# An inversion spread over three steps of GpSimd for four, with its stores and loads in another order on the DMA queue

## The chip, the cores and the metric

The kernel runs on one core of a Trainium2 chip. The metric is the device time of one execution in microseconds (us). Engines are named as in the profile: PE (TensorE), PEld (its weight load), DVE (VectorE), ACT (ScalarE), POOL (GpSimd), SP (SyncE, whose queue issues the kernel's DMAs).

## The reference, cut to what matters

Two layers on x of shape 4 x 256 x 256 (batch, tokens, features), each with adaLN modulation, a mixer and a feed-forward part. The change is in the mixer of layer 0, a gated delta rule with 16 key heads and 2 value heads for each:

```python
def step(S, inp):
    q_t, k_t, v_t, a_t, b_t = inp
    S = S * a_t[..., None, None]
    err = jnp.einsum('bhkv,bhk->bhv', S, k_t)
    v_new = (v_t - err) * b_t[..., None]
    S = S + k_t[..., None] * v_new[..., None, :]
    o = jnp.einsum('bhkv,bhk->bhv', S, q_t)
    return (S, o)
```

Ahead of it stand the projection to q, k, v, z, a causal convolution of 4 taps with SiLU and l2 norms; behind it `o * silu(z)`, an RMS norm and the product with W_out.

## The kernel before, in words

The recurrence over 256 tokens is done in two chunks of 128. Within a chunk the new values solve a system with a unit lower triangular matrix. Its inverse is built in two stages: first the diagonal blocks of 32 x 32 are inverted on POOL, then small matmuls ("merges") put them together to 64 and to 128.

**Loops.** The main loop runs over 16 key heads `kh`; a head has four steps b = 0..3, one for each element of the batch. In a step PE, ACT, DVE and POOL each have a fixed program (`pe_step`, `act_step`, `dve_step`, `pool_step`), and semaphores alone tie them. Each engine works in its own order; who waits holds up all behind it on its engine. Work for later steps is mixed in: projections of q and k are 9 steps ahead, the gram matrices and the blocks `BP` 8 steps, v and z 3 steps. The output part of a step (`ogn`, transposes into `bOT`, `OTs`, product with W_out) is done one step late.

**The path of the inverse of head kh+1, while head kh runs:**

- `sp_blocks_in(kh+2, b)` stores the 32 x 32 diagonal blocks of batch element b to DRAM (`blk_in_scratch`, four DMAs), once DVE has written `BP` (L1097).
- `sp_blocks_turn(kh+2)` loads all 64 blocks, one on each partition, into `Dm`, a part of `DT` (L1104). It needs all four stores landed, and the inversion of head kh+1 finished.
- `pool_inverse(kh+1, lo, hi)` does rows lo to hi-1 of the 31 rows of the inversion in `Tn`; a row is a product (L1045) and a subtraction (L1048), each on a semaphore of the one before. Row 0 waits for the load of `Dm`. `SPLIT[b]` says which rows are done in step b.
- Behind the rows of each step stands `pool_ro` (L1021), which takes the sums of squares `ss` from ACT (L714) and gives the RMS scale `ro`. In step 0 `pool_vpow` (L1016) follows. `act_ogn` of the next step (L722) needs `ro`, and PE's transposes `pe_ot` (L466) need `ogn`.
- `pool_inverse_start` (memset L1034, select L1035) sets `Tn` to the identity at the end of step 3; it waits until `Tn` is stored and turned.
- `act_turn` (L739) transposes the inverse on ACT into `Tt`, in two halves, in steps 2 and 3, behind `OTs`. The second half waits for the last row.
- `sp_blocks_out` (L1115) stores `Tn` and `Tt` to DRAM, two DMAs each. `sp_blocks_read` loads them back as `U` (L1123, three DMAs) and `UT` (L1128, four DMAs), once the last solve of head kh has been read out (`y`).
- Step 0 of the next head begins the merges on PE: `pe_merge_diag` (L390, L391) waits for `U`, `pe_merge_32` (L400 to L402) for `UT`.

SP is one queue in order. A wait there holds all DMAs behind it. In step 3 its order before is: blocks of b = 3, `Tn` out, turn of kh+2, `Tt` out, reads of `U` and `UT`; then, in the next head, the blocks of b = 0 of the head after.

Of the kernel before, what the change touches and what calls it, by code (L numbers as in the profile page):

```python
# [27 lines left out]
NKH, R = 16, 2  # L28
# [4 lines left out]
BLK = 32  # L33
NBLK = P // BLK
HALF = P // 2
SLOTS = NC * NBLK * B * R
# [9 lines left out]
def build(nc, x_d, wqkvz_d, wba_d, convw_d, dtb_d, alog_d, nw_d, wout_d, wg_d, sg_d, wu_d, su_d, wd_d, sd_d,  # L46
# [4 lines left out]
    def sem(name):  # L51
        if name not in sems:
            sems[name] = outer.enter_context(nc.semaphore(name))
        return sems[name]

    def wait(eng, name, value):

        if isinstance(value, int) and value <= 0:
            return
        eng.wait_ge(sem(name), value)  # L60
# [12 lines left out]
    with outer:  # L73
        def sb(name, shape, dt=F32, ctx=outer):
# [8 lines left out]
        tinv_dr, ttin_dr = (nc.dram_tensor(name, [NBLK, B, NC, R, BLK, BLK], F32, kind="Internal").ap()  # L83
                            for name in ("tinv_scratch", "tinv_t_scratch"))
# [129 lines left out]
        with ExitStack() as s1:  # L214
# [29 lines left out]
            Dm, Tt = DT[0:SLOTS], DT[SLOTS:2 * SLOTS]  # L244
            Tn = sb("Tn", [SLOTS, BLK, BLK], ctx=s1)
# [775 lines left out]
                nc.gpsimd.tensor_tensor(ro[b % 2][:], ss[b % 2][:], mhalf[:, 0:4], ALU.pow).then_inc(sem("ro"), 1)  # L1021


            SPLIT = ((0, 14), (14, 18), (18, 25), (25, BLK - 1))

            def pool_step_done(ins, value):

# [21 lines left out]
                                   kh * NTS + 2 * j + 4)  # L1049

            def pool_step(kh, p, b):
                if kh + 1 < NKH:
                    pool_inverse(kh + 1, *SPLIT[b])
                if b == B - 1 and kh + 2 < NKH:
                    pool_inverse_start(kh + 2)
                pool_ro(kh, p, b)
                if b == 0 and kh + 1 < NKH:
                    pool_vpow(kh + 1, 1 - p)
# [44 lines left out]
                wait(nc.sync, "t_step", kh * NTS)  # L1103
                nc.sync.dma_start(Dm.rearrange("s j i -> s (j i)"), blkin_dr.rearrange("n b c h j i -> (n b c h) (j i)")).then_inc(sem("blk_in"), 16)  # L1104

            def sp_blocks_out(kh, i):

                dr, src = ((tinv_dr, Tn[:]), (ttin_dr, Tt))[i]
                if i == 0:
                    wait(nc.sync, "t_step", (kh + 1) * NTS)  # L1110
                else:
                    wait(nc.sync, "t_turned", 2 * (kh + 1))
                wait(nc.sync, f"t_in{i}", kh * (48, 64)[i])
                for g in range(2):
                    nc.sync.dma_start(dr[2 * g:2 * g + 2].rearrange("n b c h j i -> (n b c h) (j i)"),  # L1115
                                      src[g * SLOTS // 2:(g + 1) * SLOTS // 2].rearrange("s j i -> s (j i)")).then_inc(sem(f"t_out{i}"), 16)

            def sp_blocks_read(kh):
                wait(nc.sync, "y", at(kh, 0, 2))
# [13 lines left out]
            @block.sync  # L1133
            def _(sp):
                for l, c_d in enumerate((c0_d, c1_d)):
                    sp.dma_start(craw[:, l, :], c_d).then_inc(sem("c_in"), 16)
                wmod_src = [w_d.rearrange("(k p) n -> p k n", p=P) for w_d in (wmod0_d, wmod1_d)]
                sp.dma_start(wmod[:, 0, :, 0:2 * D], wmod_src[0][:, :, 0:2 * D]).then_inc(sem("wmod_in0"), 16)

                def load_x(b):  # L1140
                    sp.dma_start(x[:, NC * b:NC * (b + 1), :], x_d[b].rearrange("(c p) d -> p c d", p=P)).then_inc(sem(f"x_in{b}"), 16)

                for b in range(2):
                    load_x(b)
                sp_load_qk(0)
                for b in range(2, B):
                    load_x(b)
                sp.dma_start(wba, wba_d.rearrange("(k p) n -> p k n", p=P)).then_inc(sem("wba_in"), 16)
                sp.dma_start(dtb, dtb_d.rearrange("(o h) -> o h", o=1).broadcast_to([P, NVH])).then_inc(sem("wba_in"), 16)
                sp.dma_start(alog, alog_d.rearrange("(o h) -> o h", o=1).broadcast_to([P, NVH])).then_inc(sem("wba_in"), 16)  # L1150
                sp.dma_start(nw[:], nw_d.rearrange("(p o) -> p o", o=1)).then_inc(sem("nw_in"), 16)
                sp_load_vz(0)
                for k in range(KC):
                    sp.dma_start(wmod[:, 0, k, 2 * D:MODS * D], wmod_src[0][:, k, 2 * D:MODS * D]).then_inc(sem("wmod_in1"), 16)
                sp.dma_start(wmod[:, 1], wmod_src[1]).then_inc(sem("wmod_in1"), 16)
                sp_load_qk(1)
                sp_load_wo(0)
                sp.wait_ge(sem("alpha_t"), 2)
                sp.dma_start(alpha_dr, alpT).then_inc(sem("alpha_out"), 16)
                sp_load_alb(1)  # L1160
                sp_load_vz(1)
                for b in range(B):
                    sp_blocks_in(0, b)
                sp_blocks_turn(0)
                sp_load_qk(2)
                sp_load_alb(2)
                for b in range(B - 1):
                    sp_blocks_in(1, b)
                sp_blocks_out(0, 0)
                sp_blocks_out(0, 1)  # L1170
                sp.wait_ge(sem("zero"), 2)
                sp_blocks_read(0)
                sp_blocks_in(1, B - 1)
                sp_load_qk(3)
                sp_blocks_turn(1)

                def load_ffn():
                    sp.wait_ge(sem("qk_mm"), NG)
                    sp.wait_ge(sem("wqk_split"), NKH)
                    sp.wait_ge(sem("scan"), 4 * NG)  # L1180
                    for i, (w_d, s_d) in enumerate(((wg_d, sg_d), (wu_d, su_d))):
                        sp.dma_start(wraw[i][:, 0:HT - 1, :], w_d[0:(HT - 1) * P, :].rearrange("(m p) d -> p m d", p=P)).then_inc(sem("ffn_w_in"), 16)
                        sp.dma_start(wraw[i][0:HREM, HT - 1, :], w_d[(HT - 1) * P:HID, :]).then_inc(sem("ffn_w_in"), 16)
                        sp.dma_start(wsc[:, i, 0:HT - 1], s_d[0:(HT - 1) * P].rearrange("(m p) -> p m", p=P), allow_slow_non_contiguous=True).then_inc(sem("ffn_w_in"), 16)
                        sp.dma_start(wsc[0:HREM, i, HT - 1:HT], s_d[(HT - 1) * P:HID].rearrange("(p o) -> p o", o=1)).then_inc(sem("ffn_w_in"), 16)
                    sp.dma_start(draw, wd_d.rearrange("(m p) d -> p m d", p=P)).then_inc(sem("ffn_w_in"), 16)
                    sp.dma_start(wsc[:, 2, 0:KC], sd_d.rearrange("(m p) -> p m", p=P), allow_slow_non_contiguous=True).then_inc(sem("ffn_w_in"), 16)
                    for b in range(B):
                        load_x(b)

                for kh in range(NKH - 1):
                    ahead = kh + 2 < NKH
                    if ahead:
                        sp_blocks_in(kh + 2, 0)
                    if kh + 3 < NKH:
                        sp_load_alb(kh + 3)
                    if ahead:
                        sp_load_vz(kh + 2)
                    sp_load_wo(kh + 1)
                    if kh == 1:  # L1200
                        sp.wait_ge(sem("gates"), 1)
                        for n in range(4):
                            for k in range(KC):
                                sp.dma_start(gate_dr[n, :, k * P:(k + 1) * P].rearrange("b p -> p b"), gcol[:, n, k * B:(k + 1) * B],
                                             allow_slow_non_contiguous=True).then_inc(sem("gate_out"), 16)
                    if kh == NKH - 2:
                        load_ffn()
                    if ahead:
                        sp_blocks_in(kh + 2, 1)
                        sp_blocks_in(kh + 2, 2)  # L1210
                    if kh + 4 < NKH:
                        sp_load_qk(kh + 4)
                    if ahead:
                        sp_blocks_in(kh + 2, B - 1)
                    sp_blocks_out(kh + 1, 0)
                    if ahead:
                        sp_blocks_turn(kh + 2)
                    sp_blocks_out(kh + 1, 1)
                    sp_blocks_read(kh + 1)
                sp.wait_ge(sem("gate_out"), 16 * 8)  # L1220
                sp.wait_ge(sem("z_mm"), NG)
                for n in range(4):
                    sp.dma_start(gates[:, n // 2, n % 2].rearrange("p b d -> p (b d)"),
                                 gate_dr[n:n + 1].rearrange("o b d -> o (b d)").broadcast_to([P, B * D])).then_inc(sem(f"gate_in{n // 2}"), 16)
                sp.wait_ge(sem("o"), at(NKH - 1, 0, 2))
                for i, w_d in enumerate((wq1_d, wk1_d, wv1_d, wo1_d)):
                    sp.dma_start(wn1[:, i], w_d.rearrange("(m p) d -> p m d", p=P)).then_inc(sem("w1_in"), 16)
# [808 lines left out]
```

## Time and profile before

| | |
|---|---|
| three runs | 1216.18, 1217.59, 1220.92 us (median 1217.59) |
| profiled execution | 1216.18 us, span of the core 1214.5 us |
| busy share of the span | PE 93%, PEld 81%, DVE 74%, ACT 68%, POOL 60% |
| mean granted TensorE clock | 0.968 |
| DMA | 72.8 MB in 140868 packets, 16 engines 23% busy on the main queue |

The span reaches from the first to the last instruction on the core. Up to about 147 us runs a prologue with head 0's first step; heads 0 to 15 then follow to 1020 us, and the feed-forward part of layer 0 and layer 1 to the end. A granted clock of 1.00 is 2.4 GHz, 0.50 is 1.2 GHz.

### The profile page before, as it was taken

What the parts mean: (1) busy time and instruction counts of PE and PEld (TensorE: products, weight loads), DVE (VectorE), ACT (ScalarE), POOL (GpSimd) and SP (SyncE); (2) the same over time, 40 slices, a digit from 0 to 9 for tenths busy, and PEclk for the clock granted to TensorE, in tenths of its full rate; (3) what the DMA queues carried; (4) which work ended last, traced back from release to release, by engine and by line L of the source; (5) the groups of instructions that cost most, each with busy time, mean ns of one, the idle gap of its engine ahead of it and who ended that gap; (6) DMA issues with size and microseconds to landing.
All of it is one profiled execution on the core that took longest, in us unless ns stands there. A gap on an engine that the chain in (4) does not pass through costs nothing. (4 is left out here: it accounts for less than half of the span.)

```text
span 1214.5 us, 30101 instructions
## 1 busy us (share of the span) xinstructions
PE 1125.3 (93%) x10744; PEld 980.4 (81%) x10744; DVE 903.9 (74%) x2304; ACT 824.7 (68%) x2225; POOL 724.4 (60%) x1187
## 2 busy tenths in 40 slices
PE   7795799999999999999999999999998798998975
PEld 6685688888888888988888888888887787776654
DVE  6878587988888897989897898888792525328764
ACT  6333577777777777777777777877775665219983
POOL 3274677787878776877778787777676702114211
PEclk9778899999999999999999999999998989999998
DMA  5211315522231313141322313131215130002000
GB/s 185 64 57 29 94 39 82 56 69 58 65 92 41 82 41 82 41 106 45 82 55 67 62 62 92 40 82 32 48 34 158 27 112 1 1 6 70 2 19 18
DMA packets 140868, 72.80 MB, mean 60 GB/s; under 512 B 114184, under 2 KB 130064, under 8 KB 138800
## 3 DMA queue, kind: packets, MB, share of 16 engines
q1 hardware_dynamic: 140720, 70.88, 23.4%
q8 instruction: 86, 1.41, 0.5%
q14 instruction: 62, 0.51, 0.2%
HBM read 57.06 MB, written 13.78 MB: 58 GB/s over the span
## 5 line engine op out<-in xcount | busy, mean ns | idle before, releaser
L1048 POOL TENSOR_TENSOR Tn<-Tn,tmp 64x31 f32<-64x31 f32 (+15 forms) x496 | 275.8, 556 | 38.9
L1045 POOL TENSOR_TENSOR tmp<-DT,Tn 64x31 f32<-64x31 f32 (+15 forms) x496 | 244.7, 493 | 51.0 <-DMA DT<-blk_in_scratch 17.0
L855 DVE SCALAR_TENSOR_TENSOR cv<-bank,cw,cv 128x255 f32<-128x255 f32 (+2 forms) x384 | 155.0, 472 | 74.0 <-ACT cv L653 73.9
L855 DVE SCALAR_TENSOR_TENSOR cqk<-bank,cw,cqk 128x255 f32<-128x255 f32 (+2 forms) x384 | 155.2, 473 | 26.2 <-ACT cqk L653 26.2
L1021 POOL TENSOR_TENSOR ro<-ss,mhalf 128x4 f32<-128x4 f32 x64 | 71.9, 1124 | 139.2 <-issue 90.6
L915 DVE SCALAR_TENSOR_TENSOR BP<-bank,cj,E 128x512 f32<-128x512 f32 (+1 forms) x256 | 140.4, 611 | 2.4 <-DVE cj L900 0.2
L476 PE MATMUL bank<-wo,OTs 128*128 128x256 f32 x512 | 125.2, 388 | 0.0
L476 PEld LDWEIGHTS bank<-wo,OTs 128*128 128x128 f32 x512 | 94.1, 194 | 11.6 <-issue 0.5
L455 PE MATMUL bank<-Y,BP 128*128 128x128 f32 x512 | 95.7, 290 | 2.3 <-issue 0.5
L686 ACT ACTIVATE Y<-bank 128x256 f32<-128x256 f32 x128 | 48.9, 382 | 72.0 <-PE bank L442 70.4
L722 ACT ACTIVATE ogn<-og,ro 128x128 f32<-128x128 f32 x256 | 81.7, 395 | 22.7 <-POOL ro L1021 22.6
L314 PE MATMUL bank<-hh,wqk_hi 128*128 128x256 f32 x256 | 81.0, 316 | 12.6 <-DVE wqk_lo L874 9.3
L714 ACT ACTIVATE junk<-og 128x129 f32<-128x129 f32 x256 | 79.5, 310 | 17.0 <-issue 4.8
L344 PE MATMUL bank<-hh,wvz_hi 128*128 128x256 f32 x256 | 80.5, 314 | 4.8 <-ACT hT L667 4.8
L455 PEld LDWEIGHTS bank<-Y,BP 128*128 128x128 f32 x512 | 73.0, 193 | 14.3 <-ACT Y L686 13.7
L354 PE MATMUL bank<-wvz_hi,hh 128*128 128x256 f32 x256 | 82.6, 323 | 1.5
L927 DVE SCALAR_TENSOR_TENSOR og<-bank,vsc,hT 128x256 f32<-128x256 f32 x128 | 55.5, 475 | 32.6 <-PE bank L457 32.6
L314 PE MATMUL bank<-hh,wqk_lo 128*128 128x256 f32 x256 | 75.2, 294 | 0.0
L314 PE MATMUL bank<-hl,wqk_hi 128*128 128x256 f32 x256 | 75.0, 293 | 0.0
L324 PE MATMUL bank<-sqk 128*128 128x512 f32 x128 | 67.9, 612 | 6.3 <-DVE BP L915 4.9
L344 PE MATMUL bank<-hl,wvz_hi 128*128 128x256 f32 x256 | 73.4, 287 | 0.0
L344 PE MATMUL bank<-hh,wvz_lo 128*128 128x256 f32 x256 | 73.4, 287 | 0.0
(209 smaller groups left out, 3292.9 us busy)
## 6 DMA issues: line engine op xcount, KB each, us to landing
rvz<-in_L_attn_W_qkvz SPq DMA_DIRECT2D x16, 512.0 KB, 3.6
x<-alpha_scratch SPq DMA_DIRECT2D x8, 1024.0 KB, 5.0
alb<-alpha_scratch SPq DMA_DIRECT2D x7, 1024.0 KB, 5.9
rqk<-in_L_attn_W_qkvz SPq DMA_DIRECT2D x16, 256.0 KB, 2.6
wo<-in_L_attn_W_out SPq DMA_DIRECT2D x16, 256.0 KB, 3.8
blk_in_scratch<-BP SPq DMA_DIRECT2D x256, 16.0 KB, 1.5
DT<-blk_in_scratch SPq DMA_DIRECT2D x16, 256.0 KB, 3.4
tinv_scratch<-Tn SPq DMA_DIRECT2D x32, 128.0 KB, 2.1
```

The costliest lines, as they stand in the source:

```text
L314: last = nc.tensor.matmul(bQK[:, t * T:(t + 1) * T], wqk[p][w][:, k, t * DK:(t + 1) * DK], h[:, k, b * T:(b + 1) * T], start=(k + n == 0), ...
L344: last = nc.tensor.matmul(bV[:, t * T:(t + 1) * T], wvz[p][w][:, k, t * DK:(t + 1) * DK], h[:, k, b * T:(b + 1) * T], start=(k + n == 0), ...
L354: last = nc.tensor.matmul(bZ[:, c * 256:(c + 1) * 256], h[:, k, b * T + c * P:b * T + (c + 1) * P], wvz[p][w][:, k, R * DK:2 * R * DK], st ...
L455: last = nc.tensor.matmul(o, block_of(kh, b, h, 0, 0, c), Y[:, 0, h, :], start=True, stop=(c == 0))
L476: last = nc.tensor.matmul(bF[:, c * D:(c + 1) * D], OTs[:, h, c, :], wo[p][:, h, :], start=(h == 0), stop=(h == R - 1))
L714: nc.scalar.activation(junk[:], og[b % 2][:, c, h, :], ACT.Square, accum_out=ss[b % 2][:, n:n + 1]).then_inc(sem("ss"), 1)
L722: nc.scalar.activation(ogn[:, c, h, :], og[b % 2][:, c, h, 0:DK], ACT.Copy, scale=ro[b % 2][:, n:n + 1]).then_inc(sem("ogn"), 1)
L855: nc.vector.scalar_tensor_tensor(d, bk[:, t * T:(t + 1) * T - s], cw[p][:, first + t, TAPS - 1 - s:TAPS - s], d, ALU.mult, ALU.add).then_i ...
L915: nc.vector.scalar_tensor_tensor(dst, g, cj[i][:, c, h:h + 1], e, ALU.mult, ALU.mult).then_inc(sem("bp"), 1)
L1021: nc.gpsimd.tensor_tensor(ro[b % 2][:], ss[b % 2][:], mhalf[:, 0:4], ALU.pow).then_inc(sem("ro"), 1)
L1045: pool_step_done(nc.gpsimd.tensor_tensor(t, Dm[:, j, j + 1:BLK].unsqueeze(2).broadcast_to([SLOTS, r, c]), Tn[:, j, 0:c].unsqueeze(1).broad ...
L1048: pool_step_done(nc.gpsimd.tensor_tensor(Tn[:, j + 1:BLK, 0:c], Tn[:, j + 1:BLK, 0:c], t, ALU.subtract), kh * NTS + 2 * j + 4)
```

## The change

The rows of an inversion are spread over the steps in another way, three parts for four. `sp_blocks_out` becomes one function again that stores `Tn` and then `Tt`. On SP's queue in step 3 the order becomes: `Tn` out, `Tt` out, blocks of b = 3, reads of `U` and `UT`, turn of kh+2. The prologue's order of DMAs stays as it was.

```diff
-            SPLIT = ((0, 14), (14, 18), (18, 25), (25, BLK - 1))
+            SPLIT = ((0, 16), (16, 21), (21, BLK - 1))
...
             def pool_step(kh, p, b):
-                if kh + 1 < NKH:
+                if b < len(SPLIT) and kh + 1 < NKH:
                     pool_inverse(kh + 1, *SPLIT[b])
...
-            def sp_blocks_out(kh, i):
-
-                dr, src = ((tinv_dr, Tn[:]), (ttin_dr, Tt))[i]
-                if i == 0:
-                    wait(nc.sync, "t_step", (kh + 1) * NTS)
-                else:
-                    wait(nc.sync, "t_turned", 2 * (kh + 1))
-                wait(nc.sync, f"t_in{i}", kh * (48, 64)[i])
-                for g in range(2):
-                    nc.sync.dma_start(...)
+            def sp_blocks_out(kh):
+
+                wait(nc.sync, "t_step", (kh + 1) * NTS)
+                for i, (dr, src) in enumerate(((tinv_dr, Tn[:]), (ttin_dr, Tt))):
+                    if i == 1:
+                        wait(nc.sync, "t_turned", 2 * (kh + 1))
+                    wait(nc.sync, f"t_in{i}", kh * (48, 64)[i])
+                    for g in range(2):
+                        nc.sync.dma_start(...)
...
-                sp_blocks_out(0, 0)
-                sp_blocks_out(0, 1)
+                sp_blocks_out(0)
...
                     if kh + 4 < NKH:
                         sp_load_qk(kh + 4)
+                    sp_blocks_out(kh + 1)
                     if ahead:
                         sp_blocks_in(kh + 2, B - 1)
-                    sp_blocks_out(kh + 1, 0)
+                    sp_blocks_read(kh + 1)
                     if ahead:
                         sp_blocks_turn(kh + 2)
-                    sp_blocks_out(kh + 1, 1)
-                    sp_blocks_read(kh + 1)
```

## Rows read from the trace of the kernel before

**Rows 1.** The page's first part: busy us, share of the span, instructions.
```profile
PE 1125.3 (93%) x10744; PEld 980.4 (81%) x10744; DVE 903.9 (74%) x2304; ACT 824.7 (68%) x2225; POOL 724.4 (60%) x1187
```

**Rows 2.** Waits from 180 to 915 us: total us, times, longest.
```profile
POOL Tn L1034 <- DMA tinv_scratch<-Tn: 40.3, 14, 3.7
...
PE bank L466 <- ACT ogn L722: 2.8, 13, 0.2
```

**Rows 3.** SP's queue in step 3 of head 4: start, us, instruction.
```profile
401.68 1.75 SPq L1097 DMA_DIRECT2D blk_in_scratch<-BP  x4
403.57 0.80 SPq L1115 DMA_DIRECT2D tinv_scratch<-Tn  x2
404.68 0.45 SPq L1104 DMA_DIRECT2D DT<-blk_in_scratch  x1
405.91 1.37 SPq L1115 DMA_DIRECT2D tinv_t_scratch<-DT  x2
407.38 1.49 SPq L1123 DMA_DIRECT2D U<-tinv_scratch  x3
409.17 1.90 SPq L1128 DMA_DIRECT2D UT<-tinv_t_scratch  x4
```

**Rows 4.** POOL's timeline from there into step 1 of head 5.
```profile
409.59 1.01 POOL L1021 TENSOR_TENSOR ro<-ss,mhalf 128x4 f32<-128x4 f32 x1 [1.01 <-POOL Tn L1035]
410.58 0.23 POOL L1045 TENSOR_TENSOR tmp<-DT,Tn 64x31 f32<-64x31 f32 x1
...
430.56 1.01 POOL L1021 TENSOR_TENSOR ro<-ss,mhalf 128x4 f32<-128x4 f32 x1 [3.47 <-issue]
...
434.40 0.62 POOL L1045 TENSOR_TENSOR tmp<-DT,Tn 64x255 f32<-64x255 f32 x1
...
437.35 0.63 POOL L1045 TENSOR_TENSOR tmp<-DT,Tn 64x255 f32<-64x255 f32 x1
```

**Rows 5.** ACT's timeline: second half turns of heads 4 and 14, scalings in head 5.
```profile
404.78 1.10 ACT L739 ACTIVATE DT<-Tn 64x512 f32<-64x512 f32 x1
...
433.06 1.27 ACT L722 ACTIVATE ogn<-og,ro 128x128 f32<-128x128 f32 x4
...
444.12 1.27 ACT L722 ACTIVATE ogn<-og,ro 128x128 f32<-128x128 f32 x4
...
965.83 1.12 ACT L739 ACTIVATE DT<-Tn 64x512 f32<-64x512 f32 x1 [1.68 <-POOL Tn L1048]
```

**Rows 6.** PE's timeline in head 5, steps 0 to 2.
```profile
413.14 0.21 PE L390 MATMUL bank<-U,BP 32*32 32x32 f32 x1
...
434.39 0.66 PE L466 MATMUL bank<-eye,ogn 128*128 128x128 f32 x4 [0.21 <-ACT ogn L722]
...
440.12 1.02 PE L324 MATMUL bank<-sqk 128*128 128x512 f32 x2
```

**Rows 7.** The last turn of the prologue, POOL's row behind it, all turns' issue to landing.
```profile
127.67 0.45 SPq L1104 DMA_DIRECT2D DT<-blk_in_scratch  x1
...
131.29 0.32 POOL L1045 TENSOR_TENSOR tmp<-DT,Tn 64x31 f32<-64x31 f32 x1 [10.85 <-DMA DT<-blk_in_scratch]
...
DMA to landing us min/median/max: 3.2/3.4/3.8
```

**Rows 8.** PE behind stops; stretches with busy PE, PEld, DVE, ACT, POOL, clock, DMA share, GB/s.
```profile
150.11 1.12 PE L466 MATMUL bank<-eye,ogn 128*128 128x128 f32 x4 [6.52 <-ACT ogn L722]
...
158.39 1.02 PE L324 MATMUL bank<-sqk 128*128 128x512 f32 x2
...
150.11:153.00 2.89, 2.89 (x14) 2.89 (x15) 2.19 (x6) 1.55 (x5) 2.76 (x3) 0.50 0.00 0
936.68:941.00 4.32, 2.47 (x19) 2.27 (x20) 1.58 (x3) 3.95 (x16) 2.70 (x2) 1.00 0.58 181
915.04:930.00 14.96, 13.39 (x234) 11.61 (x235) 3.12 (x7) 6.49 (x14) 12.99 (x27) 0.66 0.34 79
969.67:980.00 10.33, 8.33 (x183) 7.58 (x184) 0.42 (x2) 5.69 (x16) 1.01 (x1) 0.67 0.28 44
```

More of the change, by code:

```diff
@@ L1104, in sp_blocks_turn @@
                 nc.sync.dma_start(Dm.rearrange("s j i -> s (j i)"), blkin_dr.rearrange("n b c h j i -> (n b c h) (j i)")).then_inc(sem("blk_in"), 16)
-            def sp_blocks_out(kh, i):
-                dr, src = ((tinv_dr, Tn[:]), (ttin_dr, Tt))[i]
-                if i == 0:
-                    wait(nc.sync, "t_step", (kh + 1) * NTS)
-                else:
-                    wait(nc.sync, "t_turned", 2 * (kh + 1))
-                wait(nc.sync, f"t_in{i}", kh * (48, 64)[i])
-                for g in range(2):
-                    nc.sync.dma_start(dr[2 * g:2 * g + 2].rearrange("n b c h j i -> (n b c h) (j i)"),
-                                      src[g * SLOTS // 2:(g + 1) * SLOTS // 2].rearrange("s j i -> s (j i)")).then_inc(sem(f"t_out{i}"), 16)
+            def sp_blocks_out(kh):
[5 more added lines that the diff above has]
+                    for g in range(2):
+                        nc.sync.dma_start(dr[2 * g:2 * g + 2].rearrange("n b c h j i -> (n b c h) (j i)"),
+                                          src[g * SLOTS // 2:(g + 1) * SLOTS // 2].rearrange("s j i -> s (j i)")).then_inc(sem(f"t_out{i}"), 16)
             def sp_blocks_read(kh):
```

## The prediction

> **What bounds the kernel now.** I read the page first: PE is busy 93% of the span, VectorE, the next engine, 74% [rows 1], so a wait that reaches PE costs its full length and work elsewhere is free until it makes PE wait. The page's chain of waits runs only through the last attention stage, which the change does not touch, so I went to the waits of the steady stretch, 180 to 915 us. The longest wait of PE by an engine is for `ogn` at the turning matmul L466: 13 times, 2.8 us in total, at most 0.2 us [rows 2]. PE gets there just as the data is ready: nothing to win, and no slack. POOL's memset L1034 does wait 40.3 us for the block copies [rows 2], but behind it comes only `ro` of step 3, which waits for ScalarE's sums anyway (POOL is done with it and idle for 1.01 us before `ro` at 409.59 [rows 4]). That idle time costs nothing, so removing it gives nothing.
>
> The head shown in all timelines (head 5) stands for 13 alike, heads 1 to 13, about 56 us apart ((965.83 - 404.78)/10, ScalarE's half turns of heads 14 and 4 [rows 5]). Its order: SP stores the fourth block (401.68), stores the inverse (403.57), loads the next head's blocks into `DT` (404.68, the "turn"), stores the transposed inverse (405.91), reads U and UT (407.38, 409.17) [rows 3]. POOL starts the next inversion at 410.58, when the load has long landed, ends its 14 rows 3.47 us before `ro` of step 0 at 430.56, so at 427.09 [rows 4]. ScalarE uses this `ro` at 433.06 [rows 5], and PE transposes the outcome at 434.39, after 0.21 us of waiting [rows 6]. From the end of `ro` (430.56 + 1.01) to its use lie 1.49 us. So the slack of POOL in step 0 is 3.47 + 1.49, about 5.0 us.
>
> **The change, part by part.** *The split.* Step 0 gets 16 rows for 14. Rows 14 and 15 take 437.35 - 434.40 = 2.95 us [rows 4]. Step 1 gets five rows for four, step 2 ten for seven, step 3 none. POOL's total work is the same.
>
> *The stores.* The inverse is complete in step 2, so its store goes out earlier, before step 3. The transposed one cannot: it waits for ScalarE's second half turn, behind `OTs` of step 3 in ScalarE's order. That ends at 404.78 + 1.10 = 405.88, and the store followed at 405.91 [rows 3, 5]. It is not POOL that holds it. SP now stands at this wait, and the fourth block's four stores, done before at 401.68, queue behind it.
>
> *The turn behind the reads.* Issues on SP, counted from 405.9: the two transposed stores 0.9 (0.80 for the like pair at 403.57; 1.47 to the next issue in this head), four block stores 1.8, three U reads 1.6, four UT reads 2.0, each row's duration with about 0.1 between [rows 3]. That makes 6.3: the turn is issued at 412.2 instead of 404.68. From its issue to the first row that waited for it were 131.29 - 127.67 = 3.6 us in the prologue, the issue-to-landing times being 3.2 to 3.8 [rows 7]. So the first row starts at 415.8 for 410.58, 5.2 us late. The turn also waits for the fourth block's stores to land; they are issued by 408.6, and 3.6 us for a much larger copy says that they are down by then.
>
> *Sum in step 0.* 415.8 + 16.5 (14 rows, 410.58 to 427.09) + 2.95 = 435.3; `ro` with its gap 1.1: 436.4. ScalarE wants it at 433.06: **3.4 us late**. Check by slack: 5.2 + 2.95 - 5.0 is 3.2, the same within the gaps. Behind ScalarE's `ogn` stand the taps of v, Y and OTs in order, and PE stands at L466 with `R`, `o`, `f` and z behind it, so all of it moves. Nothing fills the hole; the next head has the same, because the turn is tied to ScalarE's step 3, which moved with everything. Bounds: 3.0 with the landing at 3.2; 4.4 with 1.47 for the stores, a landing of 3.8 beside the reads and a slow `ro`.
>
> *Step 1.* `ro` to 436.4, the power of the scales 2.8 (the gap up to 434.40 [rows 4]), five rows at about 1.45: 446.5, `ro` 447.7. The use in step 2 stood at 444.12 [rows 5]; 3.4 later it falls at 447.5, and later still if the clock falls as below: 0 to 0.3 us more. Step 2's ten rows, at 1.45 at most, end by 463; ScalarE's next half turn comes a head period behind 404.78, beyond 460 + 3.4: free.
>
> *U and UT.* U's last issue comes near 409.7 (405.9 + 0.9 + 1.8 + 1.1). Even with the landing of the larger turn, 3.2 us, it is there at 412.9; PE needs it at 413.14 [rows 6]. Free, but the margin is thin.
>
> *The clock.* Each stop of PE would now be 3.4 + 0.2. In this trace one of 1.85 us (936.68 to 941.00 less 2.47 busy) was followed by full clock, 1.00. One of 6.52 us was followed by 0.50, the lower level of 1.2 GHz, and stretches that begin with stops of 2.00 and 1.57 us have a mean of 0.67 and 0.66, so part of them ran at that level too (there the first work is 32x32 matmuls) [rows 8]. So I expect the clock to fall at nearly every one. Price: from L466 to the next step's gram matmul were 440.12 - 434.39 = 5.73 us at full clock [rows 6], and 158.39 - 150.11 = 8.28 after the 6.52 stop, mostly at half [rows 8]. So 0 to 2.5 us per stop; I take 1.8, nearer the upper end, since the stop is well over 2.00 but shorter than 6.52. The Trainium skill (TensorE: Matmul & The Clock Gate, section What's actually happening) says that for modelling the ramp penalty is less than 1% of a typical kernel's span; by that the clock would cost at most about 12 us here, not 23, and the time would be about 1275. No row here shows repeated short stops.
>
> *Heads 0, 14 and 15.* In head 0 PE already waits for this `ro`, those 6.52 us [rows 8], behind a turn that the change leaves in place: the two rows are bare, +2.95. In head 14 the same lateness reaches steps that have no Q/K work: +3 to +4. Against it, ScalarE's half turn waited 1.68 us for POOL's last row there [rows 5], and PE then stopped 2.00 us at the matmuls that need U and ran partly at half clock [rows 8]; with the inverse early, this goes: -3 to -4. Net 0.
>
> **Sum:** 13 x (3.4 + 1.8) + 2.95 = 70.5 us. The profiled execution took 1216.18 us, 1.4 below the median of its runs and 1.7 above its span: 1216.2 + 70.5 = **1287 us**.
>
> **Rivals.** *B, late, but the clock holds* (25%). A stop of 1.85 us held it [rows 8], and here ordinary large matmuls stand ahead of each stop and behind it, not 32x32 ones. Then 13 x (3.4 + 0.3) + 2.95 = 51: 1267; with the lower bound of 3.0, 1258.
> *C, more than counted* (10%): the turn lands behind seven reads later than in the prologue, or U slips past its margin of some tenths: 13 x (4.4 + 2.5) + 2.95, with 3 from head 14, 96: 1312.
> *D, hidden* (5%): the turn would have to land by 410.6 + 5.0 - 2.95 = 412.7, that is be issued by 409.1; the seven reads alone stand 3.6 us in front of it after ScalarE's 405.9. It needs the reads and stores to issue at half their durations. 1217 to 1220.
> *E, faster* (3%): the mechanism is the early store at the last head: PE's 2.00 us stop and the clock behind it (0.33 of 10.33 us, 3.4 at most), and the like stop of 1.57 us a head earlier with 0.34 of 14.96 us, 5.1 at most [rows 8]: 12 together, three quarters of it likely, 1207. It decides only if the slack of 5.0 in step 0 also holds, that is if the turn is issued by 409.1.
> That the split does nothing is no rival of its own: it is the part of 2.95 in the sum, and without it 5.2 against the slack of 5.0 would leave almost nothing.
>
> **How the numbers follow.** A 57%, B 25%, C 10%, D 5%, E 3%. The point is A's. The range runs from B's lower end to most of the way to C: 1256 to 1306. 0.5% is 6 us, about what a measurement can tell from no change: slower 92% (A, B, C), same 5% (D), faster 3% (E).
>
> **What would show it.** In the trace after: SP's turn issue 6 to 7 us behind the end of ScalarE's half turn, behind the UT reads; POOL waiting for "DMA DT<-blk_in_scratch" in every head, about 4 to 5 us; 16 rows ahead of `ro` without idle time before it; "ACT ogn <- POOL ro" and "PE L466 <- ACT ogn" at 3.4 to 3.8 us in heads 1 to 13; the memset's wait for the store gone; the granted clock under 1.00 once a head; heads 61 to 62 us apart. The forecast is wrong if the turn lands before POOL is free, if heads are 56 us apart, or if the clock stays at 1.00 (then B).

## The result and the profile after

| | before | after |
|---|---|---|
| median of four runs each, us | 1218.59 (1216.18 to 1220.92) | 1309.91 (1307.82 to 1312.2) |
| ratio, with its 95% interval | | 1.075 [1.0718, 1.0783] |
| profiled execution (span), us | 1216.18 (1214.5) | 1315.33 (1313.6) |
| mean granted TensorE clock | 0.968 | 0.934 |

The change costs 91.3 us by the medians. The forecast was 70.5, that is 1287 in a range up to 1306: the direction and the chain of waits came out, the size was 20.8 us short. (1309.91 lies 22.9 above 1287, since the forecast started from the profiled 1216.2.) The two profiled executions lie 99.1 us apart; after's lies 5.4 above its median and before's 2.4 below.

After's first part of the page, beside [rows 1]. VectorE and POOL do the same instructions in 7.1 and 18.2 us more:

```profile
PE 1157.3 (88%) x10744; PEld 1011.2 (77%) x10744; DVE 911.0 (69%) x2304; ACT 827.4 (63%) x2225; POOL 742.6 (57%) x1187
```

The waits of the steady stretch, 180 to 1000 us (total us, times, longest), beside [rows 2]. The third, the fifth and the last line are one chain: POOL's first row waits for the turn, ScalarE's `ogn` for POOL's `ro`, PE for `ogn`. The first line is the old memset's wait in new dress: it no longer waits for the store but for the half turn, and still costs nothing.

```profile
POOL Tn L1034 <- ACT DT L739: 94.6, 13, 7.9
DVE cv L855 <- ACT cv L653: 83.6, 26, 5.1
POOL tmp L1045 <- DMA DT<-blk_in_scratch: 75.8, 13, 6.8
ACT Y L686 <- PE bank L442: 72.8, 66, 2.0
ACT ogn L722 <- POOL ro L1021: 69.8, 26, 5.9
...
PE bank L466 <- ACT ogn L722: 64.7, 13, 6.2
```

SP's queue in step 3 of head 4 (start, us, instruction), which answers to [rows 3]. All of it now stands behind ScalarE's half turn, and the turn is last, at 443.59:

```profile
436.45 1.40 SPq L1114 DMA_DIRECT2D tinv_t_scratch<-DT  x2
437.94 1.81 SPq L1097 DMA_DIRECT2D blk_in_scratch<-BP  x4
439.85 1.44 SPq L1122 DMA_DIRECT2D U<-tinv_scratch  x3
441.34 2.08 SPq L1127 DMA_DIRECT2D UT<-tinv_t_scratch  x4
443.59 0.45 SPq L1104 DMA_DIRECT2D DT<-blk_in_scratch  x1
```

ScalarE there, beside [rows 5]: the half turn ends at 436.42, and `ogn` of the next head's step 0 waited 5.36 us for `ro`.

```profile
435.32 1.10 ACT L739 ACTIVATE DT<-Tn 64x512 f32<-64x512 f32 x1
...
469.06 1.28 ACT L722 ACTIVATE ogn<-og,ro 128x128 f32<-128x128 f32 x4 [5.36 <-POOL ro L1021]
```

POOL, beside [rows 4]: idle up to 447.31, then 16 rows without a gap to `ro` at 468.02. One row stands out: a product of 1.46 us and its subtraction of 1.04, where the ones around take 0.6 and 0.65. Such a row stands in each of the 13 heads, in nine of them with the subtraction as the longer of the two, at 1.50 to 1.57.

```profile
447.31 0.23 POOL L1045 TENSOR_TENSOR tmp<-DT,Tn 64x31 f32<-64x31 f32 x1 [6.17 <-DMA DT<-blk_in_scratch]
...
458.84 0.63 POOL L1048 TENSOR_TENSOR Tn<-Tn,tmp 64x231 f32<-64x231 f32 x1
459.55 1.46 POOL L1045 TENSOR_TENSOR tmp<-DT,Tn 64x240 f32<-64x240 f32 x1
461.08 1.04 POOL L1048 TENSOR_TENSOR Tn<-Tn,tmp 64x240 f32<-64x240 f32 x1
462.20 0.62 POOL L1045 TENSOR_TENSOR tmp<-DT,Tn 64x247 f32<-64x247 f32 x1
...
468.02 1.01 POOL L1021 TENSOR_TENSOR ro<-ss,mhalf 128x4 f32<-128x4 f32 x1
```

VectorE at that moment works on the low parts of two weights, a subtraction with two inputs each:

```profile
459.16 1.40 DVE L878 TENSOR_TENSOR wvz_lo<-rvz,wvz_hi 128x1024 fp32r<-128x1024 f32 x1
460.48 1.08 DVE L874 TENSOR_TENSOR wqk_lo<-rqk,wqk_hi 128x512 fp32r<-128x512 f32 x1
```

The same two in the kernel before, where both fell into the 3.47 us in which POOL had nothing to do, 427.09 to 430.56 [rows 4]:

```profile
428.62 1.22 DVE L878 TENSOR_TENSOR wvz_lo<-rvz,wvz_hi 128x1024 fp32r<-128x1024 f32 x1
429.76 0.68 DVE L874 TENSOR_TENSOR wqk_lo<-rqk,wqk_hi 128x512 fp32r<-128x512 f32 x1
```

PE in head 5, beside [rows 6], and three stretches from its stop on (length, busy PE, PEld, DVE, ACT, POOL, clock, DMA share, GB/s), beside [rows 8]. After the stop PE runs at the lower level, 1.2 GHz, for most of the first two stretches, and needs 478.34 - 470.39 = 7.95 us to the gram matmul for 5.73 before:

```profile
470.39 1.12 PE L466 MATMUL bank<-eye,ogn 128*128 128x128 f32 x4 [5.69 <-ACT ogn L722]
...
478.34 1.02 PE L324 MATMUL bank<-sqk 128*128 128x512 f32 x2
```

```profile
470.39:473.00 2.61, 2.61 (x12) 2.61 (x13) 1.91 (x5) 1.27 (x4) 2.53 (x3) 0.50 0.00 0
473.00:476.00 3.00, 3.00 (x14) 2.79 (x13) 1.40 (x4) 2.47 (x7) 2.69 (x5) 0.56 0.02 5
476.00:479.00 3.00, 3.00 (x19) 2.60 (x19) 1.89 (x3) 1.64 (x7) 2.69 (x5) 1.00 0.00 0
```

**Where the 99.1 us lie.** I aligned the traces at the end of ScalarE's second half turn. It lies at 180.33 before and 184.10 after in step 3 of head 0, and at 910.65 and 1005.72 in step 3 of head 13. So 3.8 us come ahead of head 1, 91.3 us in heads 1 to 13 (13 times 7.02), and the last 4.0 behind head 13's half turn.

### The profile page after: what moved, and what is told of

Read it like the earlier page. It is cut to its first block and busy times, and to the rows that moved or that the text cites. A ratio compares the mean times of both kernels' runs of the same rounds, so it can differ in the third digit from the quotient of the medians.

```text
span 1313.6 us, 30101 instructions
## 1 busy us (share of the span) xinstructions
PE 1157.3 (88%) x10744; PEld 1011.2 (77%) x10744; DVE 911.0 (69%) x2304; ACT 827.4 (63%) x2225; POOL 742.6 (57%) x1187
## 3 DMA queue, kind: packets, MB, share of 16 engines
q8 instruction: 86, 1.41, 0.5%
## 5 line engine op out<-in xcount | busy, mean ns | idle before, releaser
L1045 POOL TENSOR_TENSOR tmp<-DT,Tn 64x31 f32<-64x31 f32 (+15 forms) x496 | 256.1, 516 | 134.7 <-DMA DT<-blk_in_scratch 99.4
L1048 POOL TENSOR_TENSOR Tn<-Tn,tmp 64x31 f32<-64x31 f32 (+15 forms) x496 | 286.0, 577 | 38.9
L476 PE MATMUL bank<-wo,OTs 128*128 128x256 f32 x512 | 130.2, 400 | 0.1
L466 PE MATMUL bank<-eye,ogn 128*128 128x128 f32 x256 | 46.2, 310 | 78.7 <-ACT ogn L722 78.5
L476 PEld LDWEIGHTS bank<-wo,OTs 128*128 128x128 f32 x512 | 98.1, 202 | 14.2 <-issue 1.8
L1021 POOL TENSOR_TENSOR ro<-ss,mhalf 128x4 f32<-128x4 f32 x64 | 67.8, 1060 | 69.8 <-ACT junk L714 41.9
L455 PE MATMUL bank<-Y,BP 128*128 128x128 f32 x512 | 102.8, 315 | 1.5 <-ACT Y L686 0.2
L466 PEld LDWEIGHTS bank<-eye,ogn 128*128 128x128 f32 x256 | 32.9, 157 | 83.0 <-ACT ogn L722 82.8
L714 ACT ACTIVATE junk<-og 128x129 f32<-128x129 f32 x256 | 79.6, 311 | 20.2 <-issue 8.3
L455 PEld LDWEIGHTS bank<-Y,BP 128*128 128x128 f32 x512 | 83.2, 220 | 10.9 <-ACT Y L686 10.9
L354 PE MATMUL bank<-wvz_hi,hh 128*128 128x256 f32 x256 | 82.5, 322 | 1.8
L1034 POOL MEMSET Tn<- 64x1024 f32 x16 | 15.1, 944 | 114.7 <-ACT DT L739 114.7
```

Of the source, the lines that this page charges most:

```text
L354: last = nc.tensor.matmul(bZ[:, c * 256:(c + 1) * 256], h[:, k, b * T + c * P:b * T + (c + 1) * P], wvz[p][w][:, k, R * DK:2 * R * DK], st ...
L455: last = nc.tensor.matmul(o, block_of(kh, b, h, 0, 0, c), Y[:, 0, h, :], start=True, stop=(c == 0))
L466: last = nc.tensor.transpose(bOT[:, n * P:(n + 1) * P], ogn[:, c, h, :], ident)
L476: last = nc.tensor.matmul(bF[:, c * D:(c + 1) * D], OTs[:, h, c, :], wo[p][:, h, :], start=(h == 0), stop=(h == R - 1))
L714: nc.scalar.activation(junk[:], og[b % 2][:, c, h, :], ACT.Square, accum_out=ss[b % 2][:, n:n + 1]).then_inc(sem("ss"), 1)
L1045: pool_step_done(nc.gpsimd.tensor_tensor(t, Dm[:, j, j + 1:BLK].unsqueeze(2).broadcast_to([SLOTS, r, c]), Tn[:, j, 0:c].unsqueeze(1).broad ...
```

## The experiments

Each kernel of the table was read like after: means over the same 13 heads, in us. "`ogn`" is the start of ScalarE's scaling of step 0, "late" is that less before's 27.24. "To gram" is the time from L466 to the next gram matmul L324, less before's 5.73 (5.73 or 5.74 in every head there).

| kernel | turn issued | first row | first row to `ro` | `ogn` | late | to gram | sum | period less 56.18 |
|---|---|---|---|---|---|---|---|---|
| before | -1.09 | 4.80 | 19.93 (3.47 idle) | 27.24 | | | | |
| after | 6.92 | 10.57 | 20.80 | 32.41 | 5.17 | 1.87 | 7.04 | 7.02 |
| split_only | -1.35 | 4.72 | 20.78 | 27.24 | 0.00 | 0.27 | 0.27 | 0.58 |
| order_only | 6.97 | 10.60 | 17.82 | 29.57 | 2.33 | 0.44 | 2.77 | 2.85 |
| blocks_first | 5.11 | 8.76 | 20.88 | 30.68 | 3.44 | 1.14 | 4.58 | 4.70 |
| filler | 6.96 | 10.57 | 20.87 | 32.48 | 5.24 | 0.21 | 5.45 | 5.95 |
| short_split_dve | 6.92 | 10.54 | 19.70 | 31.28 | 4.04 | 1.61 | 5.65 | 5.70 |
| late_balanced | 7.12 | 10.84 | 14.88 | 27.39 | 0.15 | 0.25 | 0.40 | 1.07 |

"Turn issued", "first row" and "`ogn`" count from the end of ScalarE's second half turn. The two terms "late" and "to gram" give the added period within 0.13 us where the lateness is over 2 us; the exception is filler.

"To gram" is a price of the clock only where the clock fell. In after it is: the granted clock of these 13 stretches was 0.64 to 0.79, and PE waits for nothing in them. In split_only and late_balanced the clock was 1.00 in all 13, and their 0.27 and 0.25 are small waits of PE, the largest of 0.16 to 0.34 us for VectorE's taps (`cv`) at L354.

Each kernel was measured beside the kernel before, whose median was 1216.58 or 1219.85 us there and 1218.59 beside after. A difference to after's median is uncertain by about that much, so the means per head in the table are the firmer figures.

### One part of the change at a time

split_only: the kernel before with the new split.

```diff
-            SPLIT = ((0, 14), (14, 18), (18, 25), (25, BLK - 1))
+            SPLIT = ((0, 16), (16, 21), (21, BLK - 1))
```

> The kernel before with the new rows per step (16, 5, 10, none) and the old order on SP's queue. Theory A (the late turn and the two more rows share one slack of 5.0 us in step 0, and only together exceed it): the first row still starts 4.7 us behind ScalarE's half turn, two rows cost 2.95 and less than 1.3 more beside VectorE, which fits into the 5.0; heads stay 56.2 us apart, head 0 pays 3 to 4 and heads 14 and 15 give 4 to 5 back: within 5 us of before. Rival S (the split alone makes the loss): heads near 63 us apart, about 1300.

order_only: the changed kernel with the old split.

```diff
-            SPLIT = ((0, 16), (16, 21), (21, BLK - 1))
+            SPLIT = ((0, 14), (14, 18), (18, 25), (25, BLK - 1))
```

> The changed kernel with the old rows per step (14, 4, 7, 6) and the new order on SP. Theory A: the first row starts 10.5 us behind the half turn as in the changed kernel, 14 rows take 16.5 to 17.5, so the scale is some 2 us late and PE stops about 2 us a head, with 0 to 2 us of clock: heads 58 to 60 us apart, 1243 to 1270. Rival O (the order alone makes the whole loss): about 1310. Rival S: about 1218.

Measured: split_only 1222.54 us beside 1216.58 for before, ratio 1.0057 [1.0031, 1.0083]; order_only 1257.06 us beside the same, 1.034 [1.0312, 1.0368]. So the parts alone cost 6.0 and 40.5 us, and together 91.3: the remaining 45 us come of both drawing on one slack, and of the longer stops costing more clock (1.87 us a head for 0.44). In split_only the two added rows end in POOL's old idle time and `ogn` is not late at all. Its 6 us are a little over what I gave it; head 1 took 61.33 us for 56.63, with one stop of PE of 3.1 us (below).

Its trace holds the cause of my error as well. POOL's last row of step 0 in head 5 now runs beside VectorE's two subtractions, and takes 1.48 and 1.07 us where the row ahead, of nearly the same size, takes 0.62 and 0.67:

```profile
435.47 0.62 POOL L1045 TENSOR_TENSOR tmp<-DT,Tn 64x255 f32<-64x255 f32 x1
436.17 0.67 POOL L1048 TENSOR_TENSOR Tn<-Tn,tmp 64x255 f32<-64x255 f32 x1
436.91 1.48 POOL L1045 TENSOR_TENSOR tmp<-DT,Tn 64x256 f32<-64x256 f32 x1
438.48 1.07 POOL L1048 TENSOR_TENSOR Tn<-Tn,tmp 64x256 f32<-64x256 f32 x1
```

In order_only 14 rows took 17.82 us, for 19.93 - 3.47 = 16.46 before. There too the rows moved onto the subtractions. I had written that 5.2 us against a slack of 5.0 "would leave almost nothing"; it left 2.33.

This kernel also shows PE's clock behind stops of middle length (head 5's and head 6's L466 and L324). Behind 2.85 us the way to the gram matmul is 7.06 us, behind 2.27 it is 5.73. Among its 13 heads the way was 7.06 to 7.10 us behind four stops, of 2.28, 2.85, 2.96 and 3.29 us, once 6.10 behind 0.21 (at a clock of 1.00), and 5.73 or 5.74 behind the other eight, of up to 2.73.

```profile
447.13 0.66 PE L466 MATMUL bank<-eye,ogn 128*128 128x128 f32 x4 [2.85 <-ACT ogn L722]
...
454.19 1.02 PE L324 MATMUL bank<-sqk 128*128 128x512 f32 x2
...
506.77 0.66 PE L466 MATMUL bank<-eye,ogn 128*128 128x128 f32 x4 [2.27 <-ACT ogn L722]
...
512.50 1.02 PE L324 MATMUL bank<-sqk 128*128 128x512 f32 x2
```

### The turn's place in the queue

blocks_first: the fourth block's stores go out ahead of the wait for the half turn, as before, so that four issues fewer stand in front of the turn.

```diff
-                    sp_blocks_out(kh + 1)
                     if ahead:
                         sp_blocks_in(kh + 2, B - 1)
+                    sp_blocks_out(kh + 1)
                     sp_blocks_read(kh + 1)
```

> The changed kernel, but the four stores of the fourth block go back ahead of the stores of the inverse; reads and turn stay as in the change. Theory A (every us that the turn stands later on the queue is a us of PE's stop): the turn is issued 1.8 us earlier, at +4.7 to +5.0 behind the half turn, the stop falls from 5.0 to about 3.1 us a head, 13 x 1.9 = 25 us less than the changed kernel, and some clock less: 1278 to 1288. Rival M (the time from turn to first row is set by landing behind the reads, not by issue): under 10 us less than the changed kernel.

Measured: 1279.38 us beside 1216.58, ratio 1.0518 [1.0479, 1.0557]. The turn is issued 1.81 us earlier (6.92 to 5.11), the length of the four stores, and `ogn` is 1.73 earlier. Hardly anything else moved, so the lateness comes down the queue one for one. The period fell by 2.32, since the shorter stops cost less clock too. Four issues fewer in front of the turn are 30.5 us of the 91.3.

### The clock

filler: PE multiplies something while it waits, so that it does not stop for long. The 30 added matmuls per head write a bank that the real transposes overwrite; the wait for the solve's `vs` was moved ahead of them. They stand in heads 1 to 13, where the expectation has 2 to 14.

```diff
-                wait(nc.tensor, "ogn", at(kh, b, 4, 4))
+                if b == 0 and 1 <= kh < NKH - 2:
+                    for _ in range(30):
+                        nc.tensor.matmul(bOT[:, 0:T], hh[:, 0, 0:P], hh[:, 0, 0:T], start=True, stop=True)
+                wait(nc.tensor, "ogn", at(kh, b, 4, 4))
```

> The changed kernel with 30 matmuls of no use (128x128 by 256 columns, results overwritten) on PE ahead of its wait for the scaled output in step 1 of heads 2 to 14, about 3.6 us of work in a stop of 5.0. Their results are not used. Theory K (the fall of the granted clock behind each stop is worth about 2 us a head): the stop shrinks to about 1.4 us, the granted clock stays at 1.00 in the steps, heads come to 61 us apart, 25 to 30 us less than the changed kernel: about 1282. Rival N (the clock costs nothing, the loss per head is all lateness of the scale): same as the changed kernel, 1310, or slower where the filler is longer than a stop.

Measured: 1296.42 us, ratio 1.066 [1.0632, 1.0688], so 13.5 us less than after, about half of what I expected. The cause shows in the same head as above. L324 follows L466 after 471.28 - 465.55 = 5.73 us, as before:

```profile
465.55 0.66 PE L469 MATMUL bank<-eye,ogn 128*128 128x128 f32 x4 [2.34 <-ACT ogn L725]
471.28 1.02 PE L324 MATMUL bank<-sqk 128*128 128x512 f32 x2
```

The stretch 500 to 600 us ran at a clock of 0.96 in after, and PE was busy 89.34 us of it:

```profile
500.00:600.00 100.00, 89.34 (x974) 79.99 (x974) 75.98 (x172) 68.17 (x175) 71.23 (x110) 0.96 0.27 68
```

In filler the same stretch ran at 1.00:

```profile
500.00:600.00 100.00, 95.72 (x1053) 86.25 (x1053) 77.89 (x171) 67.70 (x174) 74.09 (x116) 1.00 0.24 62
```

Over the 13 heads the way to the gram matmul shrank from 5.73 + 1.87 to 5.73 + 0.21, so 1.66 us a head came back at that place (two heads, behind stops of 1.99 and 2.66 us, still took 7.11 and 7.08). The period shrank by 1.07 only. A part of the rest is a wait that after does not have (waits of PE, 180 to 1000 us): the v projections at L354 stand for VectorE's taps, which start behind `ogn` on ScalarE and are as late as before. That is 5.8/13 = 0.45 us a head.

```profile
PE bank L469 <- ACT ogn L725: 23.4, 14, 2.7
PE bank L354 <- DVE cv L858: 5.8, 11, 0.9
```

So the low clock takes 1.87 us a head where it stands, and some 0.5 of that runs beside another wait: taking the clock's part alone away returns 1.1.

### VectorE beside POOL

short_split_dve: the two subtractions do one column in place of 128x1024 and 128x512 elements, for the weights of head 3 and head 5 on. These are made ahead, so both subtractions are short from head 2 on. The low parts of these weights are then stale, which leaves out that part of the product's precision; PE's work is the same.

```diff
-                nc.vector.tensor_tensor(wqk[p][1][:], rqk[:], wqk[p][0][:].bitcast(F32), ALU.subtract).then_inc(sem("wqk_split"), 1)
+                n = slice(0, 2 * DK if kh < 5 else 1)
+                nc.vector.tensor_tensor(wqk[p][1][:, :, n], rqk[:, :, n], wqk[p][0][:, :, n].bitcast(F32), ALU.subtract).then_inc(sem("wqk_split"), 1)
...
```

> The changed kernel, but VectorE's two subtractions that make the low parts of the weights (L878 and L874, about 1.9 us at the end of step 0) take one column for all, from head 3 or 5 on: the low parts of the products are stale there. Theory V (POOL's rows of step 0, shifted by 6 us, now run beside these two and are stretched by them by about 1.0 to 1.3 us): POOL's 16 rows take about 19.8 us for 20.8, the stop of PE shrinks by about 1 us a head, 10 to 16 us less than the changed kernel: about 1297. Rival L (the rows are longer for another reason, such as the DMA traffic or the semaphores, or the missing 23 us lie in the clock): same as the changed kernel, 1310 within 3.

Measured: 1289.08 us beside 1219.85, ratio 1.0578 [1.0533, 1.0624]: 20.8 us below after, more than the 10 to 16 I expected. POOL's timeline in the same head: the row of 240 elements now takes 0.62 and 0.69 us, for 1.46 and 1.04 in after, and the way from the first row to `ro` is 463.99 - 444.43 = 19.56 for 20.71.

```profile
444.43 0.23 POOL L1047 TENSOR_TENSOR tmp<-DT,Tn 64x31 f32<-64x31 f32 x1 [5.77 <-DMA DT<-blk_in_scratch]
...
456.68 0.62 POOL L1047 TENSOR_TENSOR tmp<-DT,Tn 64x240 f32<-64x240 f32 x1
457.38 0.69 POOL L1050 TENSOR_TENSOR Tn<-Tn,tmp 64x240 f32<-64x240 f32 x1
...
463.99 1.01 POOL L1023 TENSOR_TENSOR ro<-ss,mhalf 128x4 f32<-128x4 f32 x1
```

VectorE there: 0.15 and 0.45 us in place of 1.40 and 1.08.

```profile
456.69 0.15 DVE L880 TENSOR_TENSOR wvz_lo<-rvz,wvz_hi 128x2 fp32r<-128x2 f32 x1
456.88 0.45 DVE L875 TENSOR_TENSOR wqk_lo<-rqk,wqk_hi 128x2 fp32r<-128x2 f32 x1
```

Per head the lateness fell by 1.13 and the clock term by 0.26, the period by 1.32, which makes 17 us. The profiled executions are 20.2 us apart, and the rest, 3.6 us, lies behind head 13's half turn, a stretch that differs by up to 9 us between the kernels of this study. In the twelve heads that the edit reaches, the way from the first row to `ro` fell from 20.79 to 19.61 us, beside the 19.5 of the prediction. So the collision costs 1.1 us per head of time on the path, averaged over the 13, and with the clock behind it 1.3.

### The late turn with fewer rows in front

late_balanced: the order of the change, with two rows fewer in step 0 than before.

```diff
-            SPLIT = ((0, 16), (16, 21), (21, BLK - 1))
+            SPLIT = ((0, 12), (12, 17), (17, 25), (25, BLK - 1))
```

> The changed kernel with the rows spread as 12, 5, 8 and 6 over the four steps; the turn stays behind the reads. Theory A (what counts is that POOL reaches each step's scale in time, and the late turn only takes 5.8 us of its idle time): the scale of step 0 is in time again, those of steps 2 and 3 some tenths late, heads 56.2 to 57.5 us apart, 1216 to 1236. Rival T (the late turn itself costs PE, by U, UT or the DMA traffic, whatever POOL has to do): near order_only, 1250 or more.

Measured: 1231.79 us beside 1219.85, ratio 1.012 [1.0083, 1.0158]. `ogn` is 0.15 us late, and PE's wait for it is back at 3.4 us in all (PE's waits, 180 to 921 us). So with the late turn in place, the split decides whether it costs 12 us or 91. The other 12 us are small new waits: PE's waits come to 13.2 us here, for 3.6 in the same heads before (180 to 911 us). They are for `cv` and for `UT`, whose reads are also late, and in head 1 there are stops of 1.8 us at L400 and of 1.9 at L455. That gives 9.6 of the 13.9 us (13 times 1.07) a place; for the other 4.3 I have none.

```profile
PE bank L466 <- ACT ogn L722: 3.4, 13, 0.6
PE bank L354 <- DVE cv L855: 2.6, 6, 0.7
PE bank L400 <- DMA UT<-tinv_t_scratch: 2.3, 3, 0.8
```

### A version that beats both

If rows in step 0 are what PE waits for, head 0, whose PE stood 6.52 us at L466 [rows 8], wants fewer of them; and the stop ahead of head 15 wants the inverse of the last head earlier. fitted_ends does both and leaves heads 1 to 12 alone. In head 13 the turn goes last, behind the reads.

```diff
-            SPLIT = ((0, 14), (14, 18), (18, 25), (25, BLK - 1))
+            SPLIT = {0: ((0, 11), (11, 15), (15, 23), (23, BLK - 1)),
+                     NKH - 3: ((0, 15), (15, 20), (20, 29), (29, BLK - 1)),
+                     NKH - 2: ((0, 16), (16, 21), (21, 29), (29, BLK - 1))}
...
-                    pool_inverse(kh + 1, *SPLIT[b])
+                    pool_inverse(kh + 1, *SPLIT.get(kh, ((0, 14), (14, 18), (18, 25), (25, BLK - 1)))[b])
...
+                    late = kh == NKH - 3
+                    if late:
+                        sp_blocks_out(kh + 1, 0)
                     if ahead:
                         sp_blocks_in(kh + 2, B - 1)
-                    sp_blocks_out(kh + 1, 0)
-                    if ahead:
+                    if not late:
+                        sp_blocks_out(kh + 1, 0)
+                    if ahead and not late:
                         sp_blocks_turn(kh + 2)
                     sp_blocks_out(kh + 1, 1)
                     sp_blocks_read(kh + 1)
+                    if late:
+                        sp_blocks_turn(kh + 2)
```

> The kernel before, heads 1 to 12 untouched. In head 0 the rows are 11, 4, 8, 8; in head 13 they are 15, 5, 9, 2 with the inverse stored ahead of the last blocks and the turn behind the reads; in head 14 they are 16, 5, 8, 2. Theory A: PE's stop in head 0 falls from 6.5 to about 2 us, the stops for U at the start of heads 14 and 15 (1.57 and 2.00 us) nearly go, with part of the clock behind them: 8 to 13 us less than before, 1204 to 1210. Rival N (the work that fills these stops is late anyway by other waits): within 3 us of before.

Measured: 1213.53 us beside 1219.85, ratio 0.9966 [0.9944, 0.9987], less than I expected. PE's timeline shows why: the stop in head 0 fell to 1.39 us, but in head 14, where 16 rows met the late turn, PE stood 6.89 us. It is the mechanism of the change itself, which I had walked into again. The stops of 1.57 and 2.00 us for `U` ahead of heads 14 and 15 are gone, as expected. The profiled execution also has a stop of 3.7 us in head 1, behind the wait named "remote" of the last section.

```profile
145.98 0.66 PE L466 MATMUL bank<-eye,ogn 128*128 128x128 f32 x4 [1.39 <-ACT ogn L722]
...
940.93 1.11 PE L466 MATMUL bank<-eye,ogn 128*128 128x128 f32 x4 [6.89 <-ACT ogn L722]
```

fitted_turn_early puts the turn of head 13 back ahead of the transposed store and the reads.

```diff
-                    if ahead and not late:
+                    if ahead:
                         sp_blocks_turn(kh + 2)
                     sp_blocks_out(kh + 1, 1)
                     sp_blocks_read(kh + 1)
-                    if late:
-                        sp_blocks_turn(kh + 2)
```

> As fitted_ends, but the last turn (for head 15) goes back ahead of the store of the transposed inverse: in head 13 SP's order is inverse out, last blocks, turn, transposed out, reads. In fitted_ends the reads gained 1.5 us there and PE then stopped 6.9 us for the scale of head 14's step 0, whose first row had started 8.65 us behind the half turn. Theory A: the first row now starts near 5, the scale is ready with ScalarE's sums, the stop of 6.9 us shrinks by 3 to 4 us: 3 us less than fitted_ends, 1208 to 1212. Rival N (the stop is made by the sums, not by the rows): as fitted_ends within 1 us.

Measured: 1210.27 us beside 1217.95, ratio 0.9937 [0.9907, 0.9967]. The 6.89 us stop is gone, as this row shows; a stop of 1.5 us at the first merge of head 14 is back. It is the fastest kernel of this study, 7.7 us (0.6%) under the kernel before.

```profile
938.39 1.05 PE L466 MATMUL bank<-eye,ogn 128*128 128x128 f32 x4
```

## Why the prediction missed, step by step

- **Nothing to win at the memset, no slack at L466.** Held: the memset still waits, now for the half turn, and PE takes the lateness in full (sum and period in the table).
- **The turn's issue at +6.3.** It came at +6.92 in the mean. The queue is the one foretold. In five heads the turn was issued at 6.53 to 6.57, 0.2 us over the sum; in the others single issues took longer, so that it came as late as 8.06. In the head shown this was a transposed store, 1.40 us for the pair for the 0.9 that I had taken from the like pair, though their own row in [rows 3] had 1.37; in head 8 it was a block store of 1.53. The bound of 4.4 held such a case, and I did not choose it. Cost 0.6 us a head, 8 us in all.
- **Landing 3.6.** 3.65.
- **The rows, 16.5 + 2.95 = 19.5. This is the term that failed:** 20.80, which is 1.3 us a head and 17 us in all. I took durations of 14 rows where they stood and moved them by five us, without asking what else runs there. The idle 3.47 us in front of `ro` were the time in which VectorE's subtractions ran freely; rows moved there collide with them. split_only shows the stretched row alone, short_split_dve takes the collision away and gets 1.1 of the 1.3 back. Its 1289.08 us lie inside the range.
- **Lateness 3.4.** 5.17: 0.6 from the queue and 1.3 from the rows, less 0.1 that the sum had rounded up. Over 13 heads this is 23 us, more than the whole miss of 20.8.
- **The clock, 1.8 a head.** 1.87 at the place where I priced it, and every one of the 13 ways to the gram matmul was longer (6.78 to 8.26 us for 5.73). Rival B, that it holds, is out. The Trainium skill (TensorE: Matmul & The Clock Gate, section What's actually happening) puts the ramp penalty, for modelling, at less than 1% of a typical span; the prediction worked out 12 us from it. Here filler's 13.5 us are 1.0% of 1310, and 13 x 1.87 = 24 us at the place are 1.9%; the measurement at the place is above the page's figure, for a kernel that stops once a head.
- **Step 1 and the U reads free.** Held: PE waited in all 3.7 us at the merges L400 and L402 over 13 heads, and for `ogn` 13 times, once a head.
- **Head 0, +2.95.** PE's stop there grew from 6.52 to 9.50 us, by 2.98; the way from POOL's first row to `ro` grew by 3.07. The 3.8 us ahead of head 1 are these 3.07 and two things the sum did not hold. The first row of POOL in this trace started at 133.49 for 131.29 [rows 7], behind a turn that the change leaves in place, and I read these 2.2 us as the execution's own. The way to the gram matmul behind the stop took 6.78 us for 8.28, which gives 1.5 back.
- **Heads 14 and 15, net 0.** The early inverse took away the stop of 2.00 us ahead of head 15 [rows 8], and a late `ogn` put one of 2.7 into head 14, as foretold. At 260 us behind head 13's half turn, well into the last attention stage, the same matmul (on the transposed probabilities) starts at 1170.46 before and 1265.71 after: 95.25 us apart, for 95.07 at that half turn. So the 4.0 us come behind that. The two stretches of before from there on:

```profile
1170.65:1190.65 20.00, 15.23 (x159) 10.61 (x157) 11.18 (x58) 16.85 (x66) 2.01 (x3) 1.00 0.05 15
1190.65:1210.65 20.00, 12.60 (x78) 8.91 (x78) 7.88 (x22) 5.23 (x14) 4.77 (x7) 0.83 0.04 14
```

The same two of after, at a lower clock in both. I read the 4.0 as this execution's, since the time behind head 13's half turn lay between 300.1 and 309.1 us in the kernels of this study (303.8 before, 307.9 after); that was not tested by itself.

```profile
1265.72:1285.72 20.00, 16.18 (x154) 11.43 (x154) 9.71 (x55) 15.20 (x60) 2.02 (x3) 0.91 0.05 15
1285.72:1305.72 20.00, 12.56 (x77) 8.46 (x75) 9.37 (x25) 7.17 (x21) 4.78 (x7) 0.73 0.04 14
```

- **The sum.** 13 x (5.17 + 1.87) = 91.5, plus 2.95 for head 0: 94.5, for 70.5 forecast and 91.3 between the medians. Rival C reached 1312, close to the result, by the bounds of the queue and the clock; a slower row was in neither. The range ended at 1306 because I had let part of C out of it.

## What to carry to other kernels

A duration read in one place holds there: before moving work of POOL, look at what VectorE does at the new place, and ask what the idle time that you are about to fill was good for. Two edits that draw on one slack are to be priced together (here 6 and 40 us apart, 91 together), and a queue behind a late wait costs its issues one by one. Spread the rows in front of a deadline so that they fit behind the load they wait for: with 12 rows for 16 the same late load cost 12 us.

## What was not expected of the hardware

- **POOL and VectorE hold each other up.** A product of 240 elements on 64 partitions took 0.62 us alone and 1.46 beside VectorE's subtraction with two inputs; its subtraction 0.69 and 1.04. In the other direction `wqk_lo` took 0.68 us while POOL stood and 1.08 beside its rows. The Trainium skill (SBUF — State Buffer, section SBUF: two separate sides) describes an exclusive lock on ports that the two engines share, in force, among other cases, when VectorE's operation has two inputs in SBUF and POOL's reads SBUF. The rows agree: POOL's product of 459.55 ended at 461.01, some 0.45 us behind the end of VectorE's subtraction at 460.56.
- **A stop's length does not alone decide the clock.** In order_only the way behind a stop of 2.28 us was 7.10 us, and behind one of 2.73 it was 5.73. In filler it was 7.11 behind 1.99 and 5.73 behind 2.67.
- **A wait named "remote".** In split_only's head 1 ScalarE stood once for 3.8 us at its taps L653, and PE with it. Such a wait also stands in head 1 of fitted_ends (3.6 us) and of late_balanced (2.6), and not in before or after. From 217 to 222 us, up to 6 us ahead of it, the DMA share in split_only's trace was 1.41 at 12 GB/s, many small packets that move little; SP had issued eight stores of `modT` (L1204) from 209.18 on. That alone is not the cause: before has them too, with a share of 1.47 from 210 to 216 us, and no such wait. The row of split_only's waits, 222 to 231 us; its cause stays open.

```profile
ACT cv L653 <- remote: 3.8, 1, 3.8
```
